# A four-layer gated transformer: expert tiles activated in place in PSUM, and nine routing steps in an earlier place

**Trace summary.** One profiled execution on the slowest core, in us unless ns is written; L12 is line 12 of the kernel. 1 busy time (PEld: TensorE's weight loads), 2 busy tenths in 40 slices (PEclk: granted clock), 3 DMA queues, 4 the chain that ended last, 5 costly groups with the idle time before them and its releaser, 6 DMA issues.

```text
span 715.8 us, 10320 instructions
## 1 busy us (share of the span) xinstructions
PE 658.0 (92%) x3606; PEld 477.7 (67%) x3617; DVE 482.7 (67%) x1093; ACT 440.7 (62%) x822; POOL 183.2 (26%) x215
## 2 busy tenths in 40 slices
PE   5979999998998999998999999997889997979997
PEld 2669996465666766776677667764545665757775
DVE  3576674587658567378657784468975753769996
ACT  5565454877656748676358486645237654968873
POOL 4333000541232051232432412031022001314531
PEclk9899999999899999999999999999999999989999
DMA  5120002020002010202020200010002000110001
GB/s 139 53 83 11 1 1 75 1 89 2 0 16 73 1 30 15 74 1 89 16 74 1 67 22 1 0 48 1 1 1 60 2 1 1 49 40 0 1 1 29
DMA packets 27361, 20.98 MB, mean 29 GB/s; under 512 B 5409, under 2 KB 22571, under 8 KB 27311
## 3 DMA queue, kind: packets, MB, share of 16 engines
q1 hardware_dynamic: 26591, 20.29, 9.5%
q10 hardware_dynamic: 720, 0.04, 0.1%
HBM read 19.80 MB, written 0.52 MB: 28 GB/s over the span
## 4 chain that ended last, share of the span: by engine, by line
PE 62%; DVE 16%; ACT 14%; issue 5%; POOL 2%; DMA 1%; SPq 0%; DVEq 0%; ACTq 0%; POOLq 0%
PE PS L1524 54%; ACT PS L870 3%; PE PS L1775 3%; ACT H1h L867 2%; ACT H2h L867 2%; PE PS L1639 2%; ACT XN L775 1%; DVE H2l L1227 1%; PE PS L1797 1%; ACT WH L759 1%; PE PS L1692 1%; DVE ST L1044 1%; ACT ATT L759 1%; PE PS L1545 1%; DVE QS L1369 1%
## 5 line engine op out<-in xcount | busy, mean ns | idle before, releaser
L669 POOL TENSOR_TENSOR WL<-RAW,WH 128x512 fp32r<-128x512 f32 (+2 forms) x76 | 89.5, 1191 | 142.7 <-ACT WH L759 142.4
L1227 DVE TENSOR_TENSOR H2l<-PS,H2h 128x512 fp32r<-128x512 f32 x72 | 49.4, 689 | 56.5 <-ACT PS L870 55.9
L759 ACT ACTIVATE ATT<-PS 77x512 f32<-77x512 f32 (+5 forms) x92 | 46.6, 533 | 33.9 <-PE PS L1982 17.4
L661 POOL TENSOR_TENSOR RSTD<-VE,MHALF 128x4 f32<-128x4 f32 x18 | 18.9, 1051 | 185.4 <-DVE VE L1054 149.7
L1524 PE MATMUL PS<-H1h,WH 128*128 128x512 f32 x146 | 60.4, 414 | 2.2 <-DVE H1l L1227 2.2
L687 POOL TENSOR_TENSOR XT<-XT,YW 128x512 f32<-128x512 f32 x24 | 32.3, 1344 | 113.9 <-DVE YW L1164 113.9
L1524 PE MATMUL PS<-XTh,WH 128*128 128x512 f32 x128 | 54.3, 424 | 7.1 <-DVE XTl L1072 4.1
L1524 PE MATMUL PS<-MB,identb 128*128 128x512 bf16 (+1 forms) x235 | 57.4, 365 | 0.8 <-issue 0.3
L1524 PE MATMUL PS<-H1l,WH 128*128 128x512 f32 x146 | 57.5, 394 | 0.0
L1524 PE MATMUL PS<-H1h,WL 128*128 128x512 f32 x146 | 57.3, 392 | 0.0
L1524 PE MATMUL PS<-H2h,WH 128*128 128x512 f32 (+1 forms) x108 | 49.2, 455 | 4.2 <-DVE H2l L1227 2.2
(11 more groups left out here) (254 smaller groups left out, 1668.0 us busy)
## 6 DMA issues: line engine op xcount, KB each, us to landing
RAW<-in_L_ffn_spec_W SPq DMA_DIRECT2D x4, 1024.0 KB, 5.5
RAW<-in_L_ffn_w SPq DMA_DIRECT2D x16, 256.0 KB, 3.0
RAW<-in_L_ffn_up_W SPq DMA_DIRECT2D x8, 256.0 KB, 2.6
RAW<-in_L_ffn_down_W SPq DMA_DIRECT2D x8, 256.0 KB, 3.0
RAW<-in_L_ffn_spec1a_W SPq DMA_DIRECT2D x2, 512.0 KB, 4.3
RAW<-in_L_ffn_spec1b_W SPq DMA_DIRECT2D x2, 512.0 KB, 6.1
RAW<-in_L_ffn_wg SPq DMA_DIRECT2D x4, 176.0 KB, 2.6
RAW<-in_L_ffn_wu SPq DMA_DIRECT2D x4, 176.0 KB, 2.8
```

Of the source, the lines that this page charges most:

```text
L661: step(g.tensor_tensor(RSTD[:, c], VE[:, c], MHALF[:, c], ALU.pow))
L669: g.tensor_tensor(lo, RAW[0:r["rows"], r["raw"] + s["c0"]:r["raw"] + s["c1"]], hi.bitcast(fp32), ALU.subtract).then_inc(lo_done, 1)
L759: return s.activation(o, i, ACT.Copy)
L1227: v.tensor_tensor(lo, full, hi.bitcast(fp32), ALU.subtract).then_inc(split_done, 1)
```

**Old kernel.**

| what | value |
|---|---|
| median of 3 runs | 715.89 us |
| the profiled execution, its own time | 717.53 us |
| its span | 715.8 us, granted clock 0.974 |
| busy in the span | TensorE 658.0 us (92%), VectorE 482.7 us (67%), ScalarE 440.7 us (62%), GpSimd 183.2 us (26%) |
| layer 3, experts | from about 603 us to the end |
| L1227, low part from G, at 640 to 700 us | 41 subtractions, mean 1018 ns (H1l) and 1041 ns (H2l) |
| L1227, low part from PSUM, at 250 to 480 us | 97 subtractions, mean 689 ns |
| L1226, high part by VectorE from G, at 640 to 700 us | 21 copies, mean 572 ns (H1h) and 635 ns (H2h) |
| granted clock at 622 to 632, 632 to 640 us | 0.91, 0.68 |

**Reference program.**

```python
# layer 0: mixture of 8 experts, 2 per token, and a shared one
hg = jnp.einsum('th,ehi->eti', xf, wg)
hu = jnp.einsum('th,ehi->eti', xf, wu)
eo = jnp.einsum('eti,eih->eth', jax.nn.silu(hg) * hu, wd)
y = jnp.einsum('te,eth->th', wdense, eo)      # wdense: softmax, top 2, divided by their sum
...
# layer 3: 8 experts of 128 -> 512 -> 128, 2 per token
h = jax.nn.relu(jnp.einsum('td,edh->eth', xf, w1) + b1[:, None, :])
y = jnp.einsum('eth,ehd->etd', h, w2) + b2[:, None, :]
out = jnp.einsum('etd,te->td', y, gf)
```

**Patch.** In layer 3 the second activation writes in place into the PSUM bank, as in layer 1. VectorE reads the bank, for the low part and for its own high parts, and the bank goes back to TensorE after the subtraction. The four slots of G and the wait for them are gone there. In layer 0 the routing steps 1 to 9 stand in the list ahead of the fourth gate_up tile of the first unit, rather than dealt out through the second unit.

```diff
--- before.py
+++ after.py
@@ -121,10 +121,10 @@
         more = strips(n + 1) if n + 1 < E0P else []
         if n == 0:
             r = route(0)
-            order[0] += a[0:2] + chain("x_last") + a[2:3] + chain("x_gate") + r[0:1] + a[3:4] + more
+            order[0] += a[0:2] + chain("x_last") + a[2:3] + chain("x_gate") + r[0:10] + a[3:4] + more
         elif n == 1:
             u = weave(a, b, c, more)
-            u, r = dealt(u, r[1:], 2)
+            u, r = dealt(u, r[10:], 2)
             order[0] += u + r
         elif n == E0P + 2:
             order[0] += weave(a, b, c) + chain("y_copy")
@@ -241,7 +241,7 @@
 
     spread_done = {}
     n = dict(spread=0, weigh=0, job=0, act=0, dve=0, hid=0, down=0, norm=0, strip=0, add=0)
-    readers, slot_free = [], []
+    readers = []
     for layer in (0, 1, 3):
         for s in before[layer] + order[layer]:
             k = s["kind"]
@@ -262,12 +262,7 @@
             elif k in ("up", "spec1a", "spec2", "turn"):
                 n["act"] += 1
                 n["hid"] += 1
-                if layer == 1:
-                    readers.append(("split", n["hid"]))
-                else:
-                    readers.append(("act", n["act"]))
-                    s["g"] = len(slot_free)
-                    slot_free.append(n["hid"])
+                readers.append(("split", n["hid"]))
             elif k in ("spec0", "spec1b"):
                 n["dve"] += 1
                 n["norm"] += 1
@@ -294,14 +289,14 @@
         a["after_unit"] = max([b["unit"] for b in over if b["unit"] != a["unit"]], default=None)
         over = [b for b in areas[:a["n"]] if b["raw"] < a["raw"] + a["cols"] and a["raw"] < b["raw"] + b["cols"]]
         a["after_strip"] = max([b["ready"] for b in over], default=0)
-    return before, order, readers, slot_free, areas
+    return before, order, readers, areas
 
 
 def program(nc, a, out):
     fp32, fp32r = mybir.dt.float32, mybir.dt.float32r
     bf16, i32, u32 = mybir.dt.bfloat16, mybir.dt.int32, mybir.dt.uint32
     ALU, ACT, AX = mybir.AluOpType, mybir.ActivationFunctionType, mybir.AxisListType
-    BEFORE, ORDER, READERS, SLOT_FREE, AREAS = plan()
+    BEFORE, ORDER, READERS, AREAS = plan()
     NRING = len(RING)
     LAST0, LAST1, LAST3 = ORDER[0][-1], ORDER[1][-1], ORDER[3][-1]
 
@@ -848,8 +843,6 @@
                         copy(HID[s_["buf"]][0][0:rows, i * HALF:(i + 1) * HALF], bank[0:rows, :]).then_inc(act_high, 1)
                     else:
                         act.wait_ge(ring_full, j + 1)
-                        if layer == 3 and s_["g"] >= 4:
-                            act.wait_ge(split_done, SLOT_FREE[s_["g"] - 4])
                         scale = 1.0
                         if layer == 3:
                             func, bias = ACT.Relu, FB3[:, 4 * e + i:4 * e + i + 1]
@@ -866,8 +859,7 @@
                         if s_["hi"] == "act":
                             s.activation(HID[s_["buf"]][0][:, i * HALF:(i + 1) * HALF], bank[:, :], func,
                                          bias=bias, scale=scale)
-                        full = bank[:, :] if layer == 1 else G[:, s_["g"] % 4, :]
-                        s.activation(full, bank[:, :], func, bias=bias, scale=scale).then_inc(act_freed, 1)
+                        s.activation(bank[:, :], bank[:, :], func, bias=bias, scale=scale).then_inc(act_freed, 1)
 
             def attention(first, scale):
 
@@ -1220,7 +1212,7 @@
                         v.tensor_tensor(lo, bank[0:rows, :], hi.bitcast(fp32), ALU.subtract).then_inc(split_done, 1)
                     elif kind in ("up", "spec1a", "spec2", "turn"):
                         hi, lo = (m[:, i * HALF:(i + 1) * HALF] for m in HID[s["buf"]])
-                        full = ring_bank(layer, j)[:, :] if layer == 1 else G[:, s["g"] % 4, :]
+                        full = ring_bank(layer, j)[:, :]
                         dve.wait_ge(act_freed, s["act"])
                         if s["hi"] == "dve":
                             now(v.tensor_copy(hi, full))
```

**Estimate beforehand.** TensorE was taken to bound layer 3's steady stretch. Slot wait 0.8 + shorter waits 1.8 - late tile 0.6 + clock 0.6 = 2.6 us faster, 713.3 us; range 710.8 to 715.9 us.

**Outcome.** New time over old: 0.9889, so faster.

The changed kernel took 709.65 us, the median of 4 runs (707.99 to 723.65; the run of 723.65 us, at a lower clock, is left out of the ratio). The kernel before took 715.5 us (714.92 to 716.95). The ratio is 0.9889, with a 95% interval from 0.9859 to 0.9919: 1.1% faster, 5.8 to 10.1 us. The medians alone are 5.9 us apart, a quotient of 0.9918, at the edge of that interval. The forecast was 713.3 us, with a range from 710.8 us.

A forecast was written before the change was run, and what follows sets the result against it.

The forecast's parts named there:

- In the steady part of layer 3 nothing moves, whatever VectorE gains: Layer 3's experts at 640 to 700 us: TensorE is the bound, so some 13 us of VectorE relief leave the 60 us.
- ScalarE's wait for one of the four slots, 0.8 us: Layer 3's routing: ScalarE's 0.85 us wait for a slot of G ahead of the WGT copies goes, about 0.8 us gained.
- The feared loss, banks that come free later: Layer 3's routing: banks come free later, but by a count of six banks a spread at 629.5 us finds its free.
- The nine steps make layer 0's fourth gate_up tile late, and that costs 0.6 us: Layer 0: the nine moved routing steps end near 41.0 us, so the fourth gate_up tile comes 0.6 us later.
- The waits behind it shrink by 1.8 us: Layer 0, before 52.48 us: chain some 2.3 us shorter; TensorE's 1.93 us wait and smaller ones shrink by about 1.8 us.
- Half of the low clock's cost goes, 0.6 us: Layer 0, after the 1.93 us wait: matmuls took 0.63 us instead of 0.39; half of this may go, 0.6 us.
- The other side: Layer 3's routing, 623 to 626 us: banks wait for VectorE, TensorE stalls, clock stays low, 717.5 us; slower had chance 0.09.

**Why the prediction was right or wrong.**

The forecast was 2.6 us faster, 713.3 us. The direction was right, and the size was less than half of what came: the changed kernel ran at 0.9889 [0.9859, 0.9919] of the time before. The main cause is the move of nine small VectorE steps of layer 0's routing (the choice of two experts for each token) into a gap in which VectorE had idled 2.10 us; TensorE's longest pause behind it, 1.93 us, went with it, and so did the low clock that followed that pause. With that move alone the kernel ran at 0.9935 [0.9912, 0.9959], and layer 0 took 77.52 us instead of 81.48 us; the whole change has 77.53 us there. Activating layer 3's tiles in place alone gave 0.9971 [0.9948, 0.9993].

The steps of the forecast that failed are three: it took off 0.6 us for a late tile that cost nothing and put the shorter waits too low (1.2 us net, 2.37 us measured), it put the clock behind the longest pause at 0.6 us (1.58 us measured), and it had no term for the clock in later code (3.29 us between the two traces, a part of it chance).

**In the steady part of layer 3 nothing moves, whatever VectorE gains.** Right. The subtraction went from 1.02 to 0.69 us, VectorE's busy time in 60 us from 57.85 to 46.18 us, and TensorE made 260 matmuls in 60 us both times. From the start of the long run of matmuls to the end it took 81.82 us before and 81.97 us after. An engine at 96% beside one at 100% looked like a second bound and was none; the kernel's list has the low parts used only two units later, which would explain it, but no run varied that distance.

**ScalarE's wait for one of the four slots, 0.8 us.** The mechanism was right, the size too small: the stage with layer 3's routing went from 40.66 to 39.35 us, 1.31 us. The pause for the WGT copies shrank from 2.27 to 1.25 us, 1.0 us, and the rest is in the stretch behind it, which took 4.50 us from the first matmul that uses WGT, at a granted clock of 0.58, and then 4.17 us, at 1.00. That slots are the cause, and not PSUM, is shown by the kernel before with eight slots in SBUF: 39.35 us as well. Four traces of kernels that wait for one of four slots have 40.42 to 40.75 us there, four of kernels that don't 39.32 to 39.37 us. The feared loss, banks that come free later, is one pause of 0.18 us.

**The nine steps make layer 0's fourth gate_up tile late, and that costs 0.6 us.** The tile was late: TensorE's pause there rose from 0.60 to 1.12 us. The cost was none. VectorE's next tile waited 1.03 us for ScalarE before and 0.51 us after, and began 4.46 and 4.45 us from the first routing step. The forecast should not have taken the 0.6 us off.

**The waits behind it shrink by 1.8 us.** Too small. With the late tile counted in, the pauses named fell from 4.49 us (0.60, 0.51, 0.30, 0.18, 0.97, 1.93) to 2.54 us (1.12, 0.30, 0.35, 0.77), so by 1.95 us net and 2.47 us gross, near the 2.3 us of VectorE's work that the forecast had seen leave the chain. Without the clock, layer 0 gained 3.95 - 1.58 = 2.37 us, where the forecast had 1.8 - 0.6 = 1.2 us. VectorE's own idle time tells it best: from the first routing step to the last it idled 2.10 and 1.03 us before, 0.32 and 0.51 us after, 2.30 us less. Behind these gaps the timelines show no pause of VectorE in either kernel, so all that it did in them came off in full: the turn of hidden tiles that TensorE had waited 1.93 us for began 15.61 us after the first routing step, and then 13.27 us, 2.34 us earlier. The forecast had added up single pauses of TensorE instead.

**Half of the low clock's cost goes, 0.6 us.** Of the terms of the sum this one was off by most in proportion, 0.6 us where 1.58 us came. Behind the pause of 1.93 us TensorE ran at the lower of its two levels (matmuls in 0.63 us and not in 0.39). The forecast took part of that away for a shorter pause, and in truth the pause went altogether and the whole low stretch with it. With seven dummy matmuls put into that pause, and the wait kept as it was, layer 0 took 79.90 us: 1.58 us for the clock alone. A second run says the same: with the routing dealt four steps at a time the pauses summed to 4.69 us, as much as before, but the longest was 1.46 us; the clock stayed up and layer 0 gained 1.39 us. How long a pause must be, no run here tells. The Trainium skill, in "TensorE: Matmul & The Clock Gate", section "What's actually happening", says that a clock gate lets through a share of the pulses by how busy the engine has been recently. The traces agree as far as this: the granted clock of 50 to 60 us was 0.83 with the pause and 1.00 with dummies in it or with its waiting in smaller pieces.

**Clock in code that did not change.** The forecast had no term for it. The stage from the end of layer 0 to layer 1's first tiles took 92.60 us before and 89.31 us after with the same code. It holds none, one or two stretches of low clock, 1.4 to 2.0 us each by the differences between the traces: none in the changed kernel and with the routing dealt four at a time (89.31, 89.34 us), one with the dummies, with the steps moved alone and with 28 extra matmuls (90.87 to 91.26 us), two in the kernel before, with in place alone and with eight slots (92.24 to 92.60 us). The changed kernel and the one with the steps moved alone have the same code up to there, and differ by 1.95 us, so part of the 8.5 us between the two traces is chance. Not all of it need be: all three kernels whose layer 0 ran into the low clock show two such stretches, none of the five others does, and the dummies made the whole kernel faster by 3.0 us or more where layer 0 explains 1.58 us. The mean clock of whole executions points the same way: 0.983 to 0.985 in the five with the dummies that the ratio rests on, 0.967 to 0.981 in 28 of the kernel before. What ties the two is open. The attempt to bring the low stretches back, by 28 extra matmuls in the changed kernel, gave one of two. The two stages that the change sets give 3.95 + 1.31 = 5.3 us. The measured 5.8 to 10.1 us is more than that, if by the medians (5.9 us apart) only just, and the clock further on is where the trace has the rest.

**The other side.** The strongest way to a slower kernel was TensorE starved of banks while VectorE works through layer 3's routing, 717.5 us. It did not come about: the one pause for a bank was 0.18 us.

**What to carry to other kernels.**

In a stretch where one engine walks through a chain of small steps and another waits for its end, look for idle time of the first engine ahead of the chain and put steps there; count the gain as the idle time filled (here 2.30 us for 2.37 us gained), not pause by pause, and charge for a tile made late only if the engine doesn't wait right behind it anyway. Price the longest pause of TensorE twice: its length, and the low clock behind it, which here cost 1.58 us behind 1.93 us; cutting a pause into pieces or filling it with dummies got the second part back here though the first stayed. When a buffer moves to PSUM and a wait for its slots goes with it, try more slots alone before the gain is put down to the faster reads.

**What the runs showed of the hardware.**

Subtractions of 128x512 with both operands in SBUF took 0.69 us where GpSimd was idle (605 to 610 us of the kernel before), and 1.02 to 1.04 us on average at 640 to 700 us, where it was busy 25.77 of 60 us; with one operand in PSUM they took 0.69 us also where GpSimd was busy 21.79 of 60 us. The Trainium skill, in "SBUF — State Buffer", section "Who interferes with whom", has VectorE and GpSimd take turns at a shared pair of SBUF ports. The traces agree: small steps of layer 3's routing are held up too, as in this timeline of the kernel before.

```profile
621.28 0.23 DVE L1123 TENSOR_TENSOR RT<-RT 128x64 f32<-128x64 f32 x1
621.29 1.38 POOL L669 TENSOR_TENSOR WL<-RAW,WH 128x512 fp32r<-128x512 f32 x1 [7.81 <-ACT WH L759]
...
621.54 1.21 DVE L1125 TENSOR_TENSOR RT<-RT 128x64 f32<-128x64 f32 x1
```

A step on 128x64 elements in SBUF took 1.21 us while GpSimd's instruction ran, and the one ahead of it, of the same form, 0.23 us. The copy for the high part goes the other way: from SBUF it took 0.42 us undisturbed (0.57 to 0.64 us on average), from PSUM 0.68 us.

Layer 0, where its code and the course of the clock are the same, repeats to 0.02 us from one execution to the next (81.48, 81.47 and 81.46 us; 77.53 and 77.52 us), while whole runs of one kernel spread by 5.7 us (714.26 to 719.91 us, the kernel before). A stage that the trace isolates tells a change of 1.3 us from none; the median of ten runs did not, with eight slots.
